# A CIN recommendation tower on eight cores: ten unread matmuls on TensorE around the end of chunk 0's layer 1

## The chip, the cores and the metric

The kernel runs on one Trainium2 chip, on eight cores, as one program with the batch divided between them: each core takes 128 of 1024 rows, and the cores exchange nothing. The time is the device time of the slowest core, in microseconds (us). Engines are named as in the profile: PE (TensorE's matmuls), PEld (its weight loads), DVE (VectorE), ACT (ScalarE), POOL (GpSimd), SP (the engine that issues most DMAs; SPq is its queue). "L948" is line 948 of the kernel.

## What is computed

For each row of the batch, 39 embedding tables give 39 vectors of 16 numbers (x). Three CIN layers follow. A layer takes every product of a field of x with a row of h (h is x in layer 0), multiplies the products by a weight matrix and applies a bias and a relu; half of the outputs is the next h, the other half is summed over the 16 numbers:

```python
z = jnp.einsum('bfd,bgd->bfgd', x, h)
cur = jax.nn.relu(jnp.einsum('bfgd,fgl->bld', z, Wr) + b[None, :, None])
if i != n - 1:
    h = cur[:, :L // 2]
    direct = cur[:, L // 2:]
```

The 256 sums and 16 dense inputs go through a small network of three matrices (272 to 512 to 256 to 1). Everything is in float32.

## The kernel before

A core's 128 rows are cut into five chunks of 16, 32, 32, 32 and 16 rows, so a chunk has 256 or 512 columns (rows x 16). For each chunk there are layers 0, 1 and 2. A layer is a list of jobs (the strings in `JOBS`, line 106): "8N2" is two tiles of 128 products, from tile 8 on, of kind N. DVE makes the products of a job with one multiplication (`product`, L820), and PE contracts each tile with its weights into the layer's own PSUM bank (`ps[0]`, `ps[1]`, `ps[2]`; `contract`, L948).

There are three kinds. An N job is contracted in float32: one matmul of a tile, which the trace records as two MATMUL instructions. An S or Q job is split into a high and a low part of type fp32r: ACT rounds the high part (`split_hi`, L620), DVE (S, L827) or POOL (Q, L565) subtracts it from the products to get the low part, and PE runs three one-pass matmuls a tile, two in the pass "hi" and one in the pass "lo". `passes` (line 212) gives the order in which PE takes the passes: a "lo" pass stands later than its "hi" pass by a lag of 1 (S) or 3 (Q) jobs. For chunk 0's layer 1, whose jobs are `0N2 2Q2 8N2 12N2 18N2 10Q2 14Q2 4N2 6S2 16Q2`, that gives, with their numbers k: 0 0N, 1 2Q hi, 2 8N, 3 12N, 4 18N, 5 2Q lo, 6 10Q hi, 7 14Q hi, 8 4N, 9 6S hi, 10 10Q lo, 11 16Q hi, 12 14Q lo, 13 6S lo, 14 16Q lo.

The work is ordered by hand, engine by engine. PE's order is: matmuls that spread chunk 0's x over the partitions (`spread`, L983 and L984), chunk 0's layer 0, the rest of the spreading, chunk 0's layer 1, chunk 1's layer 0, chunk 0's layer 2, chunk 1's layer 1, chunk 2's layer 0, and so on; the last tile of a layer 0 runs beside the first job of the layer 2 that follows (`contract_side_by_side`, L967 to L969). DVE and ACT take the jobs in the same order. During chunk 0's layer 1 they also split the weights of layers 1 and 2 (`round_w`, L612, on ACT; `split_w`, L809, on DVE), and DVE copies spread tiles out of PSUM (`copy_quad`, L884; the first of these copies, of `ps[2]`, is the first to raise `quad_copied_dve`).

Buffers of products are rings: four for N, five for Q. A product waits until PE has released the buffer (`z_used`). PE starts the program with five unread float32 matmuls of 512 columns (`WARM_UP`, L976).

From chunk 1 on, x comes in another way. POOL gathers rows of the tables (L557), SP stores them in DRAM (L462 to L465) and loads them back spread over the partitions: `x_self`, `x_shift` (L483 to L490, for layer 0) and `x_quad` (L496, for layers 1 and 2). For chunk c, SP first waits until DVE has made all products of layer 0 of chunk c-1, then for the store, then loads; the loads into `x_quad` wait for the products of layer 2 of chunk c-2.

Of the kernel before, what the change touches and what calls it, by code (L numbers as in the profile page):

```python
# [34 lines left out]
L, H = 128, 64  # L35
# [8 lines left out]
CH = max(ROWS) * D  # L44
# [94 lines left out]
SUM2_AT = (9, 8)  # L139

WARM_UP = 5

QUAD_COPIES_AT, LATE1_AT, LATE2_AT = 2, 5, 9

# [84 lines left out]
def cin_tower(nc, first_ids, ids, picks, table, dense_t, w_top1, one_row, w_top2, b_top2, w_top3,  # L229
# [5 lines left out]
    with ExitStack() as ctx:  # L235
# [6 lines left out]
        def sem(name):  # L242
            return ctx.enter_context(nc.semaphore(name))
# [43 lines left out]
        w_all = sb("w_all", [P, T0 + 2 * T1, L])  # L287
# [34 lines left out]
        ps = [pb("ps_layer0"), pb("ps_layer1"), pb("ps_layer2")]  # L322
# [33 lines left out]
        quad_copied_dve = sem("quad_copied_dve")  # L356
# [560 lines left out]
        @block.tensor  # L917
        def _(pe):
            def contract(some, c, opens=True, closes=True):

                layer = some[0].layer
                bank = ps[layer][:, 0:COLS[c]]
                if layer == 2 and c == LAST:

                    bank = last_bank2
                    pe.wait_ge(ps0_read, CHUNKS)
                elif opens and c >= 1:

                    pe.wait_ge(ps_read[layer], c)

                order = passes(some)
                for k, (j, what) in enumerate(order):
                    rows = j.parts
                    first, last = opens and k == 0, closes and k == len(order) - 1
                    if what == "whole":
                        at, terms = W_AT[layer] + j.t0, [(w_all, z_of(j, c))]
                        pe.wait_ge(z_made[NAT], j.number + 1)
                    elif what == "hi":
                        at, terms = s_at[layer, j.t0], [(w, part(z_hi, j, c)) for w in (w_hi, w_lo)]
                        if layer == 1 and c == 0:  # L940
                            pe.wait_ge(w_split_made, split_tiles.index((layer, j.t0 + j.n - 2, 2)) + 1)
                        pe.wait_ge(hi_made[j.kind], j.number + 1)
                    else:
                        at, terms = s_at[layer, j.t0], [(w_hi, part(z_lo, j, c))]
                        pe.wait_ge(lo_made[j.kind], j.number + 1)
                    tiles = [(t, w, z) for t in range(j.n) for w, z in terms]
                    for n, (t, w, z) in enumerate(tiles):
                        mm = nc.tensor.matmul(bank, w[0:rows, at + t, :], z[:, t, :],  # L948
                                              start=first and n == 0, stop=last and n == len(tiles) - 1)
                    if layer == 0 and c == 0:  # L950

                        if k == len(order) - 1:
                            mm.then_inc(z_used[NAT], len(order))
                    elif what != "hi":
                        mm.then_inc(z_used[j.kind], 1)

            def contract_side_by_side(left, c0, j, c):

                assert left.kind == j.kind == NAT and j.n == 2 and j.tx + j.n == TX and not j.turned
                z_left, z, at = z_of(left, c0), z_of(j, c), W_AT[2] + j.t0  # L960
                bank0, bank2 = ps[0][:, 0:COLS[c0]], ps[2][:, 0:COLS[c]]

                pe.wait_ge(z_made[NAT], left.number + 1)
                if c >= 1:
                    pe.wait_ge(ps_read[2], c)
                pe.wait_ge(z_made[NAT], j.number + 1)
                nc.tensor.matmul(bank0, w_all[0:LEFT, left.t0, :], z_left[:, 0, :], start=False, stop=True)  # L967
                nc.tensor.matmul(bank2, w_all[LEFT:P, at + 1, :], z[LEFT:P, 1, :], start=True, stop=False)
                nc.tensor.matmul(bank2, w_all[:, at, :], z[:, 0, :], start=False, stop=False  # L969
                                 ).then_inc(z_used[NAT], 2)  # L970

            pe.wait_ge(w0_made, 1)

            for _ in range(WARM_UP):
                nc.tensor.matmul(ps[1][:], w_all[:, 0, :], w_all[:, 0:CH // L, :].rearrange("p t l -> p (t l)"),  # L976
                                 start=True, stop=True)

            def spread(bank, k0, n):

                for i in range(n):
                    to = bank[:, i * COLS[0]:(i + 1) * COLS[0]]
                    nc.tensor.matmul(to, pick(k0 + i), x_hi, start=True, stop=False)  # L983
                    mm = nc.tensor.matmul(to, pick(k0 + i), x_lo, start=False, stop=True)  # L984
                return mm

            pe.wait_ge(picks_made, 1)
            pe.wait_ge(x_hi_made, 1)
            pe.wait_ge(x_lo_made, 1)
            spread(self_ps, 0, 1).then_inc(self_spread, 1)  # L990
            for j, bank in zip(jobs[0][0], shift_banks):
                last_spread = spread(bank, PICK_SHIFT + j.t0, j.n)

                if j.t0 == 0 or j.t0 == T0 - 1:
                    last_spread.then_inc(shift_made, 1)
            spread(z_ps[:, 0, :], PICK_QUAD, 2)
            spread(z_ps[:, 1, :], PICK_QUAD + 2, 2).then_inc(quad_made, 1)
            contract(jobs[0][0], 0)

            spread(ps[2], PICK_QUAD + 8, 2).then_inc(quad_made, 1)  # L1000
            pe.wait_ge(quad_copied_act, 1)
            spread(z_ps[:, 0, :], PICK_QUAD + 4, 2)
            spread(z_ps[:, 1, :], PICK_QUAD + 6, 2).then_inc(quad_made, 1)

            for arrived in w_in[1]:
                pe.wait_ge(arrived, 16)
            for c in range(LAST):
                contract(jobs[1][c], c)
                if c == 0:

                    for arrived in w_in[2]:
                        pe.wait_ge(arrived, 16)
                    pe.wait_ge(w_split_made, len(split_tiles))
                contract(jobs[0][c + 1][:-1], c + 1, closes=False)
                contract_side_by_side(jobs[0][c + 1][-1], c + 1, jobs[2][c][0], c)
                if c < LAST - 1:
                    contract(jobs[2][c][1:], c, opens=False)

            c = LAST - 1
            contract(jobs[2][c][1:BEFORE], c, opens=False, closes=False)  # L1020
            contract(jobs[1][LAST], LAST)
            contract(jobs[2][c][BEFORE:], c, opens=False)

            contract(jobs[2][LAST], LAST)

            pe.wait_ge(top_in, TOP_LOADS * 16)

            def top1(w, x, first=False, last=False):

                for half in range(2):
                    for m in range(HALF // P):
                        at = half * HALF + m * P
                        mm = nc.tensor.matmul(ps_hid1[half][:, m * P:(m + 1) * P], w[:, at:at + P], x,  # L1034
                                              start=first and m == 0, stop=last, skip_group_check=True)
                    if last:
                        mm.then_inc(top_made, 1)

            pe.wait_ge(r01_used, CHUNKS)  # L1040
            top1(wt1_dense, dense, first=True)
            top1(wt1[:, 0, :], sum01[:])
            pe.wait_ge(r2_used, CHUNKS)
            top1(wt1[:, 1, :], sum2[:], last=True)
            for m in range(M2 // P):
                nc.tensor.matmul(ps_hid2[:, m * B:(m + 1) * B], bt2_row[:, m * P:(m + 1) * P], ones,
                                 start=m == 0, stop=False, skip_group_check=True)

            pe.wait_ge(top_read, 2)
            for m in range(M2 // P):  # L1050
                for k in range(M1 // P):
                    mm = nc.tensor.matmul(ps_hid2[:, m * B:(m + 1) * B], wt2[:, k, m * P:(m + 1) * P],  # L1052
                                          hid1[:, k * B:(k + 1) * B], start=False, stop=k == M1 // P - 1,
                                          skip_group_check=True)
            mm.then_inc(top_made, 1)

            pe.wait_ge(top_read, 3)
            for k in range(M2 // P):
                mm = nc.tensor.matmul(ps_y, wt3[:, k:k + 1], hid2[:, k * B:(k + 1) * B], start=k == 0,
                                      stop=k == M2 // P - 1)  # L1060
            mm.then_inc(top_made, 1)
# [102 lines left out]
```

## Time and profile before

| | |
|---|---|
| median of three runs | 191.4 us (191.16 to 191.63) |
| the profiled execution's own time | 192.86 us |
| its span on the slowest core, core 7 | 191.1 us |
| spans of the other cores | 186.4 to 189.7 us |
| PE busy on core 7 | 166.8 us (87%) |
| DVE, ACT, POOL busy on core 7 | 147.7, 121.9, 148.7 us |

A span runs from a core's first instruction to its last; the profiled execution's own time also has what lies around the span, 1.76 us.
### The profile page before, as it was taken

To read this page: it belongs to the slowest core of one execution; us is meant where nothing else is said; L and a number is where in the kernel's file an instruction comes from. 1 tells how busy PE (TensorE), PEld (TensorE's weight loads), DVE (VectorE), ACT (ScalarE), POOL (GpSimd) and SP (SyncE) were. 2 spreads that over 40 slices of the span, in tenths; PEclk is the share of its full clock that TensorE was granted. 3 is DMA by queue.
4 is the path that set the end of the run, shared out by engine and by line. 5 is a ranking of instruction groups with operands and counts; after the bars stand their busy time and mean duration, and the time that the engine had idled before them with its cause. 6 is when DMAs were issued, how large, how long until landed. Compare 5 with 4: busy or idle time off the path is not lost.

```text
span 191.1 us, 2211 instructions; the slowest of 8 cores (186.4 to 191.1 us)
## 1 busy us (share of the span) xinstructions
PE 166.8 (87%) x714; PEld 119.6 (63%) x714; DVE 147.7 (77%) x172; ACT 121.9 (64%) x182; POOL 148.7 (78%) x103
## 2 busy tenths in 40 slices
PE   0077988466999999699999999999999899999995
PEld 0034875355588665346666867666668657987983
DVE  0041748988989993999997998999999688998710
ACT  2062427353989760867789569979686896699311
POOL 4646748987799998659999994997999378998900
PEclk9999699976999999799999999999999999999999
DMA  4953943899982899990899981706400700000000
GB/s 36 257 134 67 279 107 64 179 174 187 244 173 41 194 173 158 235 199 6 204 195 126 243 208 35 176 4 150 124 3 0 218 13 0 0 3 0 0 0 0
DMA packets 19462, 22.03 MB, mean 115 GB/s; under 512 B 10334, under 2 KB 12660, under 8 KB 19061
## 3 DMA queue, kind: packets, MB, share of 16 engines
q1 hardware_dynamic: 17508, 21.53, 51.0%
q0 software_dynamic: 1280, 0.33, 2.3%
q10 hardware_dynamic: 663, 0.04, 0.2%
q8 instruction: 5, 0.08, 0.2%
q14 instruction: 6, 0.05, 0.1%
HBM read 21.42 MB, written 0.43 MB: 114 GB/s over the span
## 4 chain that ended last, share of the span: by engine, by line
PE 60%; DMA 18%; POOL 7%; ACT 4%; issue 4%; SPq 3%; DVE 1%; ACTq 1%
PE ps_layer L948 52%; DMA x_shift<-x_rows 6%; POOL emb L557 5%; DMA x_quad<-w0b 4%; DMA emb<-table,table_rows 4%; DMA x_rows<-emb 3%; POOL z_loQ L565 2%; ACT h_turned L674 1%; PE ps_layer L969 1%; PE ps_layer L967 1%; DMA x_shift<-emb 1%; ACTq L627 1%; ACT z_hiQ L620 1%; PE h_straight L1052 1%; PE self_ps L1034 1%
## 5 line engine op out<-in xcount | busy, mean ns | idle before, releaser
L565 POOL TENSOR_TENSOR z_loQ<-z_pool,z_hiQ 128x1024 fp32r<-128x1024 f32 (+1 forms) x53 | 108.2, 2069 | 16.4 <-ACT z_hiQ L620 15.9
L620 ACT ACTIVATE z_hiQ<-z_pool 128x1024 fp32r<-128x1024 f32 (+1 forms) x53 | 48.6, 927 | 29.8 <-DVE z_pool L820 28.5
L948 PE MATMUL ps_layer<-z_nat,w_all 128*128 128x256 f32 (+2 forms) x146 | 57.1, 522 | 1.1 <-DVE z_nat L820 1.1
L948 PE MATMUL ps_layer<-z_hiQ,w_hi 128*128 128x512 f32 (+1 forms) x112 | 42.2, 387 | 7.1 <-ACT z_hiQ L620 7.0
L557 POOL DMA_INDIRECT emb<-table,table_rows x40 | 38.5, 961 | 9.4 <-issue 5.8
L948 PEld LDWEIGHTS ps_layer<-z_nat,w_all 128*128 128x128 f32 (+1 forms) x146 | 29.0, 206 | 16.1 <-issue 11.7
L948 PE MATMUL ps_layer<-z_hiQ,w_lo 128*128 128x512 f32 (+1 forms) x112 | 38.8, 357 | 0.0
L948 PE MATMUL ps_layer<-z_loQ,w_hi 128*128 128x512 f32 (+1 forms) x112 | 33.7, 399 | 1.5 <-POOL z_loQ L565 1.4
L948 PEld LDWEIGHTS ps_layer<-z_hiQ,w_hi 128*128 128x128 f32 x112 | 21.6, 193 | 14.1 <-issue 9.1
L948 PEld LDWEIGHTS ps_layer<-z_loQ,w_hi 128*128 128x128 f32 x112 | 20.0, 195 | 9.1 <-issue 4.3
L948 PEld LDWEIGHTS ps_layer<-z_hiQ,w_lo 128*128 128x128 f32 x112 | 21.9, 195 | 3.6 <-issue 1.0
L820 DVE TENSOR_TENSOR z_pool<-x_quad,h_straight 128x1024 f32<-128x1024 f32 (+1 forms) x20 | 22.2, 1132 | 0.5 <-issue 0.5
L827 DVE TENSOR_TENSOR z_loS<-z_ps,z_hiS 128x1024 fp32r<-128x1024 f32 (+1 forms) x19 | 20.0, 1053 | 2.5 <-ACT z_hiS L620 2.5
L620 ACT ACTIVATE z_hiS<-z_ps 128x1024 fp32r<-128x1024 f32 (+1 forms) x19 | 16.9, 891 | 7.5 <-DVE z_ps L820 6.8
L674 ACT ACTIVATE h_turned<-ps_layer,bias 32x512 f32<-32x512 f32 (+1 forms) x32 | 18.9, 592 | 0.6
L820 DVE TENSOR_TENSOR z_pool<-x_quad,h_turned 128x1024 f32<-128x1024 f32 (+1 forms) x18 | 19.0, 1062 | 0.0
L820 DVE TENSOR_TENSOR z_nat<-x_quad,h_straight 128x1024 f32<-128x1024 f32 (+1 forms) x14 | 14.3, 1023 | 3.5 <-ACT h_straight L666 3.1
L976 PE MATMUL ps_layer<-w_all 128*128 128x512 f32 x10 | 6.0, 762 | 10.7 <-DVE w_all L803 10.7
L948 PE MATMUL ps_layer<-z_hiS,w_hi 128*128 128x512 f32 (+1 forms) x38 | 14.8, 395 | 0.0
L820 DVE TENSOR_TENSOR z_nat<-x_quad,h_turned 128x1024 f32<-128x1024 f32 (+1 forms) x13 | 13.9, 1089 | 0.8 <-ACT h_turned L674 0.8
L666 ACT ACTIVATE h_straight<-ps_layer,bias 64x512 f32<-64x512 f32 (+1 forms) x16 | 9.5, 597 | 6.4 <-PE ps_layer L948 6.2
L948 PE MATMUL ps_layer<-z_hiS,w_lo 128*128 128x512 f32 (+1 forms) x38 | 13.6, 362 | 0.0
(88 smaller groups left out, 180.2 us busy)
## 6 DMA issues: line engine op xcount, KB each, us to landing
x_quad<-x_rows SPq DMA_DIRECT2D x36, 192.0 KB, 13.0
w_all<-w SPq DMA_DIRECT2D x8, 320.0 KB, 6.2
x_shift<-x_rows SPq DMA_DIRECT2D x2, 936.0 KB
x_shift<-x_rows SPq DMA_DIRECT2D x3, 468.0 KB
x_quad<-x_rows SPq DMA_DIRECT2D x12, 96.0 KB, 2.5
x_quad<-x_rows SPq DMA_DIRECT2D x12, 64.0 KB, 14.0
emb<-table,table_rows POOLq DMA_INDIRECT x40, 6.1
x_shift<-x_rows SPq DMA_DIRECT2D x2, 312.0 KB
```

What stands on the lines that cost most here:

```text
L557: nc.gpsimd.indirect_dma_start(out=emb[c][:, m * D:(m + 1) * D], out_offset=None, in_=table, in_offset=bass.IndirectOffsetOnAxis(ap=rows.b ...
L565: nc.gpsimd.tensor_tensor(part(z_lo, j, c), z_of(j, c), part(z_hi, j, c).bitcast(F32), ALU.subtract).then_inc(lo_made[PSPLIT], 1)
L620: nc.scalar.activation(part(z_hi, j, c), z_of(j, c), ACT.Copy).then_inc(hi_made[j.kind], 1)
L627: act.dma_start(x_nat[row0:row0 + fields, :].rearrange("f (b d) -> f b d", d=D), emb[0][0:fields * ROWS[0], m * D:(m + 1) * D]).then_inc(x ...
L666: relu = nc.scalar.activation(h_of(layer, c)[0][half * H:(half + 1) * H, 0:COLS[c]], ps[layer][0:H, 0:COLS[c]], ACT.Relu, bias=bias[0:H, l ...
L674: relu = nc.scalar.activation(h_of(layer, c)[1][k * R:(k + 1) * R, 0:COLS[c]], ps[layer][g, 0:COLS[c]], ACT.Relu, bias=bias[g, layer:layer ...
L820: nc.vector.tensor_tensor(z_of(j, c), x[0:j.parts], other[0:j.parts, 0:COLS[c]].rearrange("p (o n) -> p o n", o=1).broadcast_to([j.parts, ...
L827: nc.vector.tensor_tensor(part(z_lo, j, c), z_of(j, c), part(z_hi, j, c).bitcast(F32), ALU.subtract).then_inc(lo_made[DSPLIT], 1)
L948: mm = nc.tensor.matmul(bank, w[0:rows, at + t, :], z[:, t, :], start=first and n == 0, stop=last and n == len(tiles) - 1)
L967: nc.tensor.matmul(bank0, w_all[0:LEFT, left.t0, :], z_left[:, 0, :], start=False, stop=True)
L969: nc.tensor.matmul(bank2, w_all[:, at, :], z[:, 0, :], start=False, stop=False).then_inc(z_used[NAT], 2)
L976: nc.tensor.matmul(ps[1][:], w_all[:, 0, :], w_all[:, 0:CH // L, :].rearrange("p t l -> p (t l)"), start=True, stop=True)
```

## The change

Ten float32 matmuls of 256 columns are added on PE; they write `ps[2]`, and nobody reads what they write. In chunk 0's layer 1, two stand ahead of pass 6 (10Q hi) and two ahead of pass 7 (14Q hi). Six stand behind chunk 0's layer 1, ahead of PE's waits for layer 2's weights and of chunk 1's layer 0. As they write `ps[2]`, PE gets a wait, ahead of chunk 0's layer 1, for DVE's copy of that bank. No other engine's program changes.

```diff
+BUSY_IN = {6: 2, 7: 2}
+BUSY_TO_SHIFT = 6
...
                 order = passes(some)
                 for k, (j, what) in enumerate(order):
+                    if layer == 1 and c == 0 and k in BUSY_IN:
+                        keep_busy(ps[2], BUSY_IN[k])
...
+            def keep_busy(bank, n):
+
+                for _ in range(n):
+                    nc.tensor.matmul(bank[:, 0:CH // 2], w_all[:, 0, :],
+                                     w_all[:, 0:CH // 2 // L, :].rearrange("p t l -> p (t l)"),
+                                     start=True, stop=True)
...
             for arrived in w_in[1]:
                 pe.wait_ge(arrived, 16)
+
+            pe.wait_ge(quad_copied_dve, 1)
             for c in range(LAST):
                 contract(jobs[1][c], c)
                 if c == 0:
 
+                    keep_busy(ps[2], BUSY_TO_SHIFT)
                     for arrived in w_in[2]:
                         pe.wait_ge(arrived, 16)
```

## Rows read from the trace of the kernel before

**Rows 1.** Span of each core and its mean granted clock.
```profile
core 0: 186.9 us, clock 0.963
...
core 3: 189.7 us, clock 0.955
...
core 5: 188.5 us, clock 0.973
...
core 7: 191.1 us, clock 0.964
```

**Rows 2.** Chain that ended last on core 7: start, us, what.
```profile
61.49 11.26 DMA x_shift<-x_rows
```

**Rows 3.** Chain that ended last on core 3.
```profile
46.21 0.64 ACT z_hiQ L620
...
46.98 8.09 PE ps_layer L948 x24
...
56.76 26.66 PE ps_layer L948 x114
```

**Rows 4.** PE's waits on core 3, 51 to 182 us: us, times, longest.
```profile
PE ps_layer L967 <- DVE z_nat L820: 0.6, 1, 0.6
```

**Rows 5.** Timeline of PE, core 3: start, length, what, [idle before <-releaser].
```profile
39.02 0.36 PE L948 MATMUL ps_layer<-z_hiQ,w_hi 128*128 128x256 f32 x1 [1.47 <-ACT z_hiQ L620]
...
40.16 1.03 PE L948 MATMUL ps_layer<-z_nat,w_all 128*128 128x256 f32 x4
40.84 0.47 PE L948 MATMUL ps_layer<-z_hiS,w_hi 128*128 128x256 f32 x1
...
46.98 0.55 PE L948 MATMUL ps_layer<-z_hiQ,w_hi 128*128 128x256 f32 x1 [5.08 <-ACT z_hiQ L620]
...
49.26 2.70 PE L948 MATMUL ps_layer<-z_nat,w_all 128*128 128x512 f32 x4
```

**Rows 6.** Core 3 by stretch: us, PE busy (x), PEclk, DMA share, GB/s.
```profile
40.00:44.00 4.00, 1.90 (x13) 1.00 0.96 186
44.00:47.00 3.00, 0.01 (x1) 0.51 1.04 154
47.00:48.00 1.00, 1.00 (x5) 0.50 1.04 235
...
50.00:51.00 1.00, 1.00 (x3) 0.55 1.03 246
...
77.00:149.00 72.00, 72.00 (x277) 1.00 0.61 133
```

**Rows 7.** Page of core 7, costliest groups: the warm-up matmuls.
```profile
L976 PE MATMUL ps_layer<-w_all 128*128 128x512 f32 x10 | 6.0, 762 | 10.7 <-DVE w_all L803 10.7
```

**Rows 8.** Timeline of PE, core 7.
```profile
38.44 1.91 PE L948 MATMUL ps_layer<-z_nat,w_all 128*128 128x256 f32 x4
39.79 0.78 PE L948 MATMUL ps_layer<-z_hiS,w_hi 128*128 128x256 f32 x1
...
44.86 0.55 PE L948 MATMUL ps_layer<-z_hiQ,w_hi 128*128 128x256 f32 x1 [3.48 <-ACT z_hiQ L620]
...
78.12 0.47 PE L948 MATMUL ps_layer<-z_hiQ,w_hi 128*128 128x512 f32 x1 [1.80 <-ACT z_hiQ L620]
```

**Rows 9.** Timeline of all engines, core 7: DVE's rows.
```profile
26.36 0.69 DVE L884 COPY x_quad<-ps_layer 128x512 f32<-128x512 f32 x1 [3.17 <-PE ps_layer L984]
...
50.97 0.68 DVE L820 TENSOR_TENSOR z_nat<-x_quad,h_straight 128x512 f32<-128x512 f32 x1
```

**Rows 10.** Core 7 by stretch: columns as in rows 6.
```profile
44.00:47.00 3.00, 2.14 (x10) 0.56 1.04 201
...
78.00:79.00 1.00, 0.88 (x3) 0.75 1.06 236
...
81.00:82.00 1.00, 1.00 (x2) 0.55 0.88 216
```

**Rows 11.** Timeline of PE, core 5.
```profile
77.13 0.47 PE L948 MATMUL ps_layer<-z_hiQ,w_hi 128*128 128x512 f32 x1 [1.11 <-ACT z_hiQ L620]
```

## The prediction

> **What bounds the kernel now.** I read the spans first [rows 1]: core 7 ends last, core 3 1.4 us earlier, core 0 4.2 us earlier. So several kinds of core are candidates for the end, and the chain of each was read. On core 7 the chain runs through the load of chunk 2's `x_shift`, which starts at 61.49 us and takes 11.26 us [rows 2]; PE stands still for it, 1.80 us ahead of 78.12 us [rows 8]. There the end is set by DMA, and PE has time to spare before 78 us. On core 3 the chain is another: ACT's high part of the last job of chunk 0's layer 1 (16Q, ended at 46.85 us) releases PE at 46.98 us, and from there on the chain is PE, piece after piece [rows 3]. PE waited once in 51 to 182 us, for 0.6 us [rows 4], and was busy for all 72 us of 77 to 149 us at full clock [rows 6]. There, anything that PE does more after 46.98 us is paid in full.
>
> The third view is PE's timeline around the change on core 3 [rows 5]. It shows three places. Ahead of pass 6 (10Q hi, 39.02 us) PE waits 1.47 us. Ahead of 16Q hi (46.98 us) it waits 5.08 us. Ahead of chunk 1's layer 0 (49.26 us) the row has no wait at all: what the change fills there is not an idle stretch on this core. The last view is the granted clock: 1.00 in 40 to 44 us, 0.51 in 44 to 47 us, in which PE did next to nothing, 0.50 in 47 to 48 us, and 0.55 in 50 to 51 us, so that it came back at about 50.9 us [rows 6].
>
> **What one added matmul costs.** A float32 matmul is two MATMUL records: the five of the warm-up stand as x10 [rows 7]. The nearest rows are the four records of 4N in the same layer, with the same 128x256 shape: from 40.16 to 40.84 us on core 3 [rows 5], 0.68 us for four, 0.17 us a record at full clock [rows 6]. On core 7 the same four took from 38.44 to 39.79 us at half clock [rows 8], 1.35 us, 0.34 us a record.
>
> **The two ahead of pass 6.** Four records, 0.68 us at full clock, 1.35 us at half. The wait of 1.47 us that ends at 39.02 us takes either [rows 5]: nothing on the path. Without that wait it would be 0.68 us on PE.
>
> **The two ahead of pass 7.** No wait stands there, so passes 7 to 10 move later by 0.68 us, 1.35 us at half clock. Behind them comes the wait of 5.08 us on core 3 [rows 5], 3.48 us on core 7 [rows 8], for a high part that ACT makes from DVE's products; it does not move, as neither waits for passes 7 to 10 there (the fourth Q product and the first S product need no release of a ring of five, or of `z_ps` by PE). Nothing on the path.
>
> **The six ahead of chunk 1's layer 0.** Twelve records: 12 x 0.17 = 2.04 us at full clock, 12 x 0.34 = 4.08 us at half. On core 3 they would start at 49.26 us. By 50.9 us about 4.8 records are done at half clock, and the other 7.2 take 1.22 us: the layer starts at 52.1 us, 2.86 us later. But the 1.64 us until 50.9 us that PE spent on the layer at half clock were worth only 0.82 us, so the delay is 2.04 us. As long as the clock's rise stays where it is, the cost is the time at full clock, wherever the slow stretch lies. Nothing hides it on core 3.
>
> **What queues behind them.** The added matmuls issue no DMA and raise no semaphore. ACT's relu of layer 1 waits for 16Q lo, ahead of the six. The relus of layer 0 of chunk 1 come later by the same 2.04 us as PE itself. DVE's first product that needs a buffer of chunk 1's layer 0 is 4N of chunk 0's layer 2, at 50.97 us on core 7 [rows 9]; the buffer comes free about then after the change, and DVE's work is ahead of PE's. SP's loads for chunk 2 wait for DVE's products of layer 0, and POOL's gathers for its own work, so neither queue moves: chunk 2's `x_shift` comes when it came.
>
> **The new wait** for the copy of `ps[2]`: the copy is done at 27.05 us on core 7 [rows 9], and DVE makes the layer's first product, for which PE waits anyway, behind it. Cost nothing; with no such cover, it would be the 0.69 us of the copy.
>
> **What the clock may give back.** The passes of layer 1 and the start of layer 0 ran from 46.98 to 50.9 us at half clock on core 3; that is 3.9 us worth 1.95 us. The bounds of the gain are nothing and 1.95 us. (Below nothing is not possible by more than a few tenths: more matmuls don't lower the clock in any row.) I take 0.1 us, near the lower end: the four added matmuls leave 4.4 of the 5.08 us idle, and core 7, which idled only 3.48 us, had a mean clock of 0.56 in 44 to 47 us [rows 8, 10].
>
> The Trainium skill, page "TensorE: Matmul & The Clock Gate", section "What's actually happening", says "the default state is throttled, and activity releases the throttle". Read as a promise for this change, it would have PE at full clock from 46.98 us on, and the sum would be 2.04 - 1.95 = +0.1 us. The first rival below is that case.
>
> **The sum.** On core 3: 2.04 - 0.1 = +1.9 us, span 189.7 to 191.6 us. On core 7 the 1.80 us of idle time takes the 2.04 us but 0.2 us. And more: after that idle time the clock fell in the second from 78 us (0.75) and came back shortly before 82 us (0.55) [rows 10], about 3.4 us at half speed, 1.7 us lost. With PE busy up to 78.3 us that does not come: -1.5 us, 189.6 us. So in this execution core 3 would take over, at 191.6 us against 191.1 us. The three timed runs, though, are 1.46 us under the profiled 192.86 us. With the 1.76 us around the span, 191.4 us is a span of 189.6 us: that of a core like 3, not like 7. So I add the 1.9 us to the median: **193.3 us**, its own range 192.6 to 194.0 us.
>
> **Rivals.**
> - *The clock is held.* Enough activity in the layer, and layer 1's end and what follows run at full clock. For it: the wait ahead of pass 6 is filled by half, and passes 7 to 10 reach further into the long wait. Against: over 4 us of idle time remain. It gives 191.4 + 0.1 = 191.5 us.
> - *The late load ends the run (faster).* If in the timed runs too the last core is one like core 7, and no PE-bound core starts late, then the added matmuls only move PE's own work into the idle time at 78 us and save the fall of the clock there. This decides if no PE-bound core ends above 187.6 us before (187.6 + 2.04 = 189.6). Core 0 (186.9) would come to 188.9 us, core 5 with 1.11 us idle [rows 11] to 189.4 us, core 7 to 189.6 us: 1.5 us less than 191.1 us, so 189.9 us. Against: core 3 at 189.7 us, in the one execution shown.
> - *One core hands over to another.* The run ends on a core like 7 before and on one like 3 after, as in the sum on the profiled execution: +0.5 us, 191.9 us, at the edge of what can be told from no change.
>
> **Chances.** Forecast 0.60; clock held 0.10; late load 0.15; handing over 0.15, half of it beyond the bound. A measurement of this kernel can tell some 0.3% from no change, 0.57 us, so "same" is 190.8 to 192.0 us. Slower 0.60 + 0.07 = 0.67, same 0.10 + 0.08 = 0.18, faster 0.15. The range goes from 191.0 us, which takes in the held clock and the handing over and leaves out most of the late-load case, to 194.0 us, the upper end of the forecast (2.04 us and 0.5 us of scatter between executions).
>
> **What would show it.** Twelve MATMUL records of the new line between 16Q lo and chunk 1's layer 0, some 2 to 4 us from first to last, with no wait behind them; PE's wait for 16Q hi still over 3 us, with a clock of 0.50 after it; no wait of PE at 78 us on a core like 7, and 1.00 there. Wrong would be: PE waiting for chunk 1's first product behind the six (they were hidden), a clock of 1.00 from 44 to 51 us on the cores that end last, or a last core whose chain runs through chunk 2's `x_shift` and not through PE.

## The result and the profile after

Four timed runs of each kernel gave 193.43 us after (193.19 to 193.83) and 191.36 us before (191.16 to 191.63): a ratio of 1.0105 [1.0083, 1.0128], slower by 2.07 us. The profiled execution of after took 193.24 us, with a span of 191.4 us on core 5, which ends last. That of before took 192.86 us, 1.5 us above the median of its kernel, so the two profiles lie only 0.38 us apart; what the change costs is read from cores of one kind below. Every kernel has some executions in which one die falls behind at a lower clock or the whole is over 1.5% above its fastest, and all ratios and means here leave them out. Line numbers are 4 to 16 higher than before (POOL's L569 for L565, PE's L954 for L948); L988 is the new matmul.

The cores first: span and mean granted clock of each core of after.

```profile
core 0: 190.1 us, clock 0.990
core 1: 187.1 us, clock 0.991
...
core 5: 191.4 us, clock 0.973
...
core 7: 191.1 us, clock 0.982
```

Against the clocks of before, 0.955 to 0.981 ([rows 1] has four of them), that of most cores is higher, and the run is longer: a lower clock is not what costs the time. The page of after gives the chain's shares by engine:

```profile
PE 74%; issue 8%; ACT 6%; DMA 5%; DVE 5%; ACTq 1%; SPq 0%; DVEq 0%
```

and the page of before, whose last core waited for a load:

```profile
PE 60%; DMA 18%; POOL 7%; ACT 4%; issue 4%; SPq 3%; DVE 1%; ACTq 1%
```

The last core now ends a chain of PE; DMA is 5% of it. The chain itself on core 5 of after (start, us, what):

```profile
45.11 2.48 PE ps_layer L954 x10
47.59 4.46 PE ps_layer L988 x12
52.05 4.82 PE ps_layer L954 x14
...
58.55 26.63 PE ps_layer L954 x114
...
87.30 31.95 PE ps_layer L954 x122
```

The twelve records of L988 stand in the chain, nothing beside them. The comparable core of before is core 4, which like core 5 here ran the first 6 us behind 16Q hi at half clock:

```profile
43.47 9.08 PE ps_layer L948 x24
...
54.23 26.63 PE ps_layer L948 x114
...
82.98 31.95 PE ps_layer L948 x122
```

Take the distance from 16Q hi to the piece of 114: 54.23 - 43.47 = 10.76 us before, 58.55 - 45.11 = 13.44 us after, so 2.68 us more. Behind that the pieces are equal to 0.01 us (26.63 and 31.95). On a core like this all of the loss on PE's way arises between 45 and 58 us. (Core 5 also reached 16Q hi 1.64 us later than core 4 did; before, cores reached it at 41.8 to 47.0 us, so this is scatter between cores.)

PE's timeline on core 5 of after shows the three places of [rows 5] (start, length, what, idle before and its releaser):

```profile
35.51 1.03 PE L988 MATMUL ps_layer<-w_all 128*128 128x256 f32 x4
37.15 0.36 PE L954 MATMUL ps_layer<-z_hiQ,w_hi 128*128 128x256 f32 x1 [0.61 <-issue]
...
37.70 1.03 PE L988 MATMUL ps_layer<-w_all 128*128 128x256 f32 x4
38.38 0.47 PE L954 MATMUL ps_layer<-z_hiQ,w_hi 128*128 128x256 f32 x1
...
45.11 0.55 PE L954 MATMUL ps_layer<-z_hiQ,w_hi 128*128 128x256 f32 x1 [4.34 <-issue]
...
47.38 4.67 PE L988 MATMUL ps_layer<-w_all 128*128 128x256 f32 x12
51.89 1.88 PE L954 MATMUL ps_layer<-z_nat,w_all 128*128 128x512 f32 x4
```

The two ahead of pass 6 left 0.61 us of the wait that was 1.47 us [rows 5]; the wait ahead of 16Q hi still stands, at 4.34 us. The row at 51.89 us has no wait: PE is not held up behind the six. By stretch (us, PE busy, then PEld, DVE, ACT, POOL, granted clock, DMA share, GB/s), core 5 of after:

```profile
44.00:45.00 1.00, 0.00 (x0) 0.00 (x0) 0.91 (x2) 0.64 (x2) 0.74 (x1) 0.71 1.21 196
45.00:51.00 6.00, 5.89 (x19) 5.20 (x20) 4.83 (x6) 3.66 (x7) 3.77 (x3) 0.50 1.06 221
51.00:52.00 1.00, 1.00 (x5) 0.83 (x5) 0.61 (x2) 0.97 (x3) 0.85 (x2) 0.88 0.95 240
```

The clock fell in the wait and was at the lower level, 1.2 GHz, through layer 1's end, as in [rows 6]. Core 1 of after is one of those that ran there at full clock, and it gives the price of the six at that level:

```profile
44.55 2.75 PE L988 MATMUL ps_layer<-w_all 128*128 128x256 f32 x12
47.13 1.88 PE L954 MATMUL ps_layer<-z_nat,w_all 128*128 128x512 f32 x4
```

From 44.55 to 47.13 us is 2.58 us, **0.215 us a record**. The prediction had 0.17.

### The profile page after: what moved, and what is told of

It is laid out like the page before. It is cut to its first block, busy times and chain, and to the rows that moved or that the text cites. A ratio compares the mean times of both kernels' runs of the same rounds, so it can differ in the third digit from the quotient of the medians.

```text
span 191.4 us, 2252 instructions; the slowest of 8 cores (187.1 to 191.4 us)
## 1 busy us (share of the span) xinstructions
PE 168.9 (88%) x734; PEld 122.3 (64%) x734; DVE 147.8 (77%) x172; ACT 121.7 (64%) x182; POOL 148.8 (78%) x103
## 4 chain that ended last, share of the span: by engine, by line
PE 74%; issue 8%; ACT 6%; DMA 5%; DVE 5%; ACTq 1%; SPq 0%; DVEq 0%
PE ps_layer L954 64%; DMA x_quad<-w0b 4%; DVE w_lo L813 3%; PE ps_layer L988 2%; ACT w_hi L616 2%; PE ps_layer L973 2%; PE ps_layer L975 1%; ACT h_turned L678 1%; ACT z_hiQ L624 1%; DVE z_nat L824 1%; PE h_straight L1068 1%; ACT z_hiQ L638 1%; PE self_ps L1050 1%; PE ps_layer L1050 1%; ACTq L631 1%
## 5 line engine op out<-in xcount | busy, mean ns | idle before, releaser
L569 POOL TENSOR_TENSOR z_loQ<-z_pool,z_hiQ 128x1024 fp32r<-128x1024 f32 (+1 forms) x53 | 108.3, 2069 | 16.4 <-ACT z_hiQ L624 15.9
L954 PE MATMUL ps_layer<-z_nat,w_all 128*128 128x256 f32 (+2 forms) x146 | 54.6, 503 | 1.1 <-DVE z_nat L824 1.1
L954 PE MATMUL ps_layer<-z_hiQ,w_hi 128*128 128x512 f32 (+1 forms) x112 | 41.8, 383 | 5.3 <-issue 5.0
L954 PE MATMUL ps_layer<-z_hiQ,w_lo 128*128 128x512 f32 (+1 forms) x112 | 38.1, 351 | 0.0
L954 PEld LDWEIGHTS ps_layer<-z_nat,w_all 128*128 128x128 f32 (+1 forms) x146 | 27.6, 196 | 15.0 <-issue 10.8
L954 PE MATMUL ps_layer<-z_loQ,w_hi 128*128 128x512 f32 (+1 forms) x112 | 33.4, 397 | 1.4 <-POOL z_loQ L569 1.4
L954 PEld LDWEIGHTS ps_layer<-z_hiQ,w_hi 128*128 128x128 f32 x112 | 21.4, 191 | 11.9 <-issue 7.0
L954 PEld LDWEIGHTS ps_layer<-z_loQ,w_hi 128*128 128x128 f32 x112 | 19.8, 194 | 8.9 <-issue 4.5
L954 PEld LDWEIGHTS ps_layer<-z_hiQ,w_lo 128*128 128x128 f32 x112 | 21.4, 191 | 3.8 <-issue 1.2
L954 PE MATMUL ps_layer<-z_hiS,w_hi 128*128 128x512 f32 (+1 forms) x38 | 14.3, 383 | 0.0
L954 PE MATMUL ps_layer<-z_hiS,w_lo 128*128 128x512 f32 (+1 forms) x38 | 13.3, 357 | 0.0
## 6 DMA issues: line engine op xcount, KB each, us to landing
x_quad<-x_rows SPq DMA_DIRECT2D x36, 192.0 KB, 12.1
```

The source lines that it names most:

```text
L569: nc.gpsimd.tensor_tensor(part(z_lo, j, c), z_of(j, c), part(z_hi, j, c).bitcast(F32), ALU.subtract).then_inc(lo_made[PSPLIT], 1)
```

## The experiments

They ran on four chips, always beside the kernel before, which took 191.5 to 191.7 us there (medians). The slowest core is a maximum over eight and scatters, so each run is told in two ways: the ratio of the slowest core's time to that of the kernel before, with its interval, and the mean of the eight cores' spans, beside that of the kernel before in the same comparison (uncertain by 0.1 to 0.2 us). None of these kernels changes what is computed.

| experiment | ratio [95%] | mean span, us | before, us |
|---|---|---|---|
| four only | 1.0029 [0.9987, 1.0071] | 188.04 | 188.06 |
| four only, repeated | 1.0031 [0.9997, 1.0066] | 187.89 | 188.01 |
| six only | 1.0073 [1.0032, 1.0113] | 189.54 | 188.06 |
| the change, repeated | 1.0054 [1.0020, 1.0089] | 189.34 | 187.97 |
| four and twelve | 1.0196 [1.0143, 1.0248] | 191.94 | 188.06 |
| twelve in the wait | 1.0013 [0.9968, 1.0059] | 188.18 | 188.06 |
| POOL relieved, from before | 1.0050 [1.0020, 1.0080] | 189.16 | 188.01 |
| twelve in the wait, POOL relieved | 1.0106 [1.0064, 1.0148] | 189.18 | 188.01 |
| the same, gathers kept in place | 1.0054 [1.0013, 1.0095] | 188.05 | 187.97 |
| POOL relieved from before, gathers in place | 1.0016 [0.9977, 1.0056] | 188.31 | 187.97 |
| the former but one, with early rows | 1.0088 [1.0052, 1.0125] | 187.94 | 187.83 |
| early rows, from before | 1.0027 [1.0002, 1.0053] | 188.00 | 187.83 |

**Which part costs: the four or the six.** The first theory is the prediction's: the six are paid on PE, the four cost nothing. The rivals: the four delay the rings, or layer 1, and cost too; or the price follows the clock, so that it is that of half clock.

```diff
-BUSY_TO_SHIFT = 6
+BUSY_TO_SHIFT = 0
```

> Theory 'paid in full': the two matmuls ahead of pass 6 and the two ahead of pass 7 lie ahead of waits, so without the six this takes 191.4 us less 0 to 0.2 us for a clock that falls later: 191.2 to 191.5 us, ratio 0.999 to 1.001. Rival 'rings': the four move passes 7 to 10 later and so hold back DVE and ACT; then part of the change's +2.07 us is theirs, 0.3 to 0.9 us: 191.7 to 192.3 us. Rival 'clock': the four keep the clock up through layer 1 by themselves: up to 1.9 us less, 189.5 to 190.8 us.

```diff
-BUSY_IN = {6: 2, 7: 2}
+BUSY_IN = {}
```

> Theory 'paid in full': 12 records of 0.17 us on a PE that does not wait behind them: +2.0 us, 193.3 to 193.6 us, ratio 1.0100 to 1.0115, as with all ten. Rival 'rings': under 193.1 us, as the four are missing. Rival 'clock': the four saved something, so without them it is more than 193.9 us.

```diff
-BUSY_TO_SHIFT = 6
+BUSY_TO_SHIFT = 12
```

> Twelve in place of six ahead of chunk 1's layer 0. Theory 'paid in full': another 2.04 us, 195.4 to 195.6 us, ratio 1.021 to 1.022; at the most 0.4 us less, as the cores that wait at 78 us for a load take a part. Rival 'half clock' (the price is what they take at the clock of that stretch, 0.34 us a record): most of the second six run after the rise, so 195.4 us as well on cores that rise early, but the first six already cost 4.1 us on late ones: over 196.5 us. Rival 'hidden by the load' (PE would wait for chunk 1's x_shift anyway): under 194.5 us.

Four alone left the mean span where it was (188.04 against 188.06 us); six alone brought 1.48 us, and the second six 191.94 us, 2.4 us above six only and 2.6 us above the change as repeated. Both parts were then run again.

> The four alone once more, as the first time left 0.999 to 1.007. Theory 'paid in full': no change, 0.998 to 1.002, mean of the cores' spans within 0.2 us of before. Rival 'rings': 1.002 to 1.005 and a mean 0.3 us or more above before.

> The changed kernel once more, beside the others on one chip. Theory 'paid in full': 2.04 us on cores that run on PE, less on cores that wait for a load at 78 us: +1.5 to +2.0 us on the mean of the cores' spans, ratio of the times 1.007 to 1.012. Rival 'half clock': +2.5 us or more on the mean.

The four again: 187.89 against 188.01 us. The change again: 189.34 against 187.97 us, 1.4 us, less than the 1.5 to 2.0 us expected; its ratio, 1.0054, is about half of the first 1.0105, and that of six only, 1.0073, lay under its range too. So on the mean the loss is that of the six, and the four cost nothing. On the slowest core the four are less clear: each run alone is not told from no change, but taken together the two ratios are some 1.003 [1.000, 1.006] (an estimate from their intervals), the ratio that the rival "rings" gave for the second run, though not its mean. Against it stands that the change, with the four, was no slower than six only. The second six cost about 2.5 us, the 2.58 us that core 1 of after shows, and the first six less, 1.4 to 1.5 us here and 1.9 us in the first comparison (190.0 us in four runs against 188.15 us in the one execution shown of before). A half-clock price for all of it, some 5 us, is ruled out. The first six find some slack, the second six none.

What that slack is, the timelines show. Take the distance from the start of 16Q hi to that of the first 512-column high pass behind chunk 0's layer 2 (at some 61 us). In before it is 17.62 us on cores 4 and 5, which were at half clock until 49 us, and 16.48 to 16.52 us on cores 0, 6 and 7, where the clock came back earlier (core 6: 0.72 in 44 to 50 us). After the change it is 20.30 us on cores 2 and 5, of the first kind, and 18.68 us on core 4, also at 0.72 in 44 to 50 us: 2.7 and 2.2 us more. Cores of the second kind got 0.4 us of the 2.58 us for nothing. The rows show where. The last low passes ahead of that high pass are four records; on core 4 of after they take 0.66 us to the next start:

```profile
62.86 0.83 PE L954 MATMUL ps_layer<-z_loQ,w_hi 128*128 128x256 f32 x4
63.52 0.40 PE L954 MATMUL ps_layer<-z_hiQ,w_hi 128*128 128x512 f32 x1
```

On cores 6 and 7 of before they take 0.88 and 1.02 us. PE waited among them for POOL's low part, 0.22 us on core 6, though the row, in which four records are merged, names no wait; the six took that wait's place. The rest, some 0.15 us, is the clock: from its means in 47 to 50 us (0.90 and 0.88), it was at the lower level for 3.2 us behind 16Q hi on core 6 of before and for 2.9 us on core 4 of after. And where a core waits for chunk 2's `x_shift` anyway, more is hidden: core 0 of after still stands 1.74 us for it,

```profile
78.78 0.47 PE L954 MATMUL ps_layer<-z_hiQ,w_hi 128*128 128x512 f32 x1 [1.74 <-ACT z_hiQ L624]
```

**What a held clock is worth.** The change spends its longest filler where no wait is, and leaves the long wait empty. This one fills the wait: two each ahead of passes 6 and 7, eight ahead of 16Q hi (pass 11), none ahead of chunk 1.

```diff
-BUSY_IN = {6: 2, 7: 2}
-BUSY_TO_SHIFT = 6
+BUSY_IN = {6: 2, 7: 2, 11: 8}
+BUSY_TO_SHIFT = 0
```

> The six are gone, and eight stand ahead of pass 11 (16Q hi), in the wait that was still 4.3 us after the change: 16 records, 2.72 us at full clock, leaving 1.6 us idle. Theory 'paid in full' says that they cost nothing, as they end before 16Q hi is there, and that what the clock gives back is up to 1.95 us on cores that run on PE: 189.5 to 191.3 us, with the clock at 1.00 from 43 to 50 us on most cores. Rival 'the late load ends the run': the PE-bound cores get faster but the last core is then one that waits for chunk 2's x_shift at 78 us, so 191.0 to 191.4 us. Rival 'half clock': where the clock has fallen before, the eight take 5.4 us, over the wait, and it is slower: over 191.9 us.

The clock did as hoped. The traced execution took 193.82 us, as its core 4 ended late (192.0 us); what is read here is the stretch up to 61 us. On core 5 the timeline of PE has the filler inside the wait, which it leaves at 0.90 us, and behind it passes at the speed of full clock:

```profile
39.85 3.62 PE L988 MATMUL ps_layer<-w_all 128*128 128x256 f32 x16
44.37 0.36 PE L954 MATMUL ps_layer<-z_hiQ,w_hi 128*128 128x256 f32 x1 [0.90 <-ACT z_hiQ L624]
...
48.38 0.50 PE L954 MATMUL ps_layer<-z_hiQ,w_hi 128*128 128x512 f32 x1 [0.17 <-ACT z_hiQ L624]
...
60.53 0.51 PE L954 MATMUL ps_layer<-z_loQ,w_hi 128*128 128x256 f32 x2 [0.30 <-POOL z_loQ L569]
60.88 0.39 PE L954 MATMUL ps_layer<-z_hiQ,w_hi 128*128 128x512 f32 x1
```

The granted clock was 1.00 in all of 44 to 50 us there (same columns as above; core 5):

```profile
44.00:50.00 6.00, 5.26 (x20) 3.18 (x21) 4.97 (x7) 3.95 (x8) 3.84 (x4) 1.00 1.05 238
```

and only core 0 of the eight was below 1.00 in that stretch. The time: 188.18 against 188.06 us, a ratio of 1.0013. The same distance as above says why: 60.88 - 44.37 = 16.51 us at full clock. Core 6 of "four only", at half clock for part of it, takes 61.16 - 44.63 = 16.53 us:

```profile
44.63 0.55 PE L954 MATMUL ps_layer<-z_hiQ,w_hi 128*128 128x256 f32 x1 [4.39 <-ACT z_hiQ L624]
...
60.15 1.17 PE L954 MATMUL ps_layer<-z_loQ,w_hi 128*128 128x256 f32 x4
61.16 0.40 PE L954 MATMUL ps_layer<-z_hiQ,w_hi 128*128 128x512 f32 x1
```

```profile
44.00:50.00 6.00, 5.37 (x19) 4.03 (x20) 4.97 (x6) 3.95 (x8) 3.88 (x4) 0.72 1.07 262
```

Two clocks, one length, and POOL sets it in both: at 0.72 too, the four low records at 60.15 us take 1.01 us instead of 0.66, so PE waits 0.35 us among them. At 1.00 PE only waits more: 0.17 us at 48.38 us for ACT's high part (0.17 to 2.65 us on all eight cores, at 48 to 51 us) and 0.28 to 0.33 us at 60 to 63 us for POOL's low part (on seven of eight). With the time by which their successors come late, the waits are larger: core 1 of after, at 1.00 throughout, took 17.74 us for the same distance with the six in it, so without them PE needs some 15.2 us, and 16.51 us hold 1.3 us of waiting. So a core that POOL was holding already gets no faster. Cores 4 and 5 of before, at half clock until 49 us, were not held (17.62 us); against them the distance is 1.1 us shorter. The chain of waits on core 5 of this run names the cover, POOL, which from 48 us on does low parts and gathers in turn without a break:

```profile
48.41 2.38 POOL z_loQ L569
...
50.93 0.96 POOL emb L561
...
51.90 1.28 POOL z_loQ L569
...
59.18 1.31 POOL z_loQ L569
...
60.53 20.11 PE ps_layer L954 x70
```

The Trainium skill, page "TensorE: Matmul & The Clock Gate", section "What's actually happening", which the prediction weighed, says that activity releases the throttle: this run agrees (1.00 against 0.72). A gain of time does not show here.

**Is POOL the cover.** If so, less work for POOL ahead of 60 us lets the clock pay. The first Q job of chunk 1's layer 0 becomes an N job, whose products need no low part.

```diff
-        "0N2 2Q2 4N2 6N1"
+        "0N2 2N2 4N2 6N1"
```

> No added matmuls; in chunk 1's layer 0 the job 2Q becomes 2N, so POOL (2.4 us) and ACT (1.1 us) have one piece less ahead of layer 2 and PE's work stays about the same (two tiles: 6 records of 0.23 us as Q, 4 of 0.33 us as N). Theory 'POOL takes the gift' (the six passes of POOL from 48 us on end only at 60 to 61 us, so PE can't be earlier there than that, whatever its clock): with the clock still low from 43 to 50 us PE itself is the bound up to 61 us, so no change: within 0.3% of before, mean of the cores' spans 188.0 us within 0.4. Rival 'POOL was the bound before as well': 1 us or more less on the mean of the cores.

> The eight matmuls ahead of pass 11 and the four of the change, no six, and 2N for 2Q in chunk 1's layer 0. Theory 'POOL takes the gift': the clock stays at 1.00 from 43 to 50 us and PE no longer waits for POOL's low part at 60 us (a wait of 0.3 us on five cores of the run with eight in the wait), so the mean of the cores' spans falls by 0.7 to 1.7 us against before, to 186.4 to 187.4 us; the slowest core falls by less, as cores that wait for chunk 2's x_shift at 77 us stay where they are: 190.0 to 191.4 us. Rival 'the clock gives nothing' (the half clock hits only work that has time to spare elsewhere): mean of the cores 188.0 us within 0.4, and the wait at 60 us is found in another place.

(An N job of 512 columns takes PE 4 x 0.43 us and a Q job 6 x 0.23 us, by the prices that the rows of after show, so this also adds 0.3 us on PE, which the expectation, with 0.33 us a record, did not count.) Both were slower by 1.2 us on the mean, for a reason of their own: gathers stand between POOL's jobs by count, so with one job less a gather slid behind POOL's idle time, at 83 us, and POOL's last jobs came late. Core 1 of the first of the two, POOL and then PE:

```profile
80.62 2.37 POOL L565 TENSOR_TENSOR z_loQ<-z_pool,z_hiQ 128x1024 fp32r<-128x1024 f32 x1 [2.51 <-ACT z_hiQ L620]
83.15 0.96 POOL L557 DMA_INDIRECT emb<-table,table_rows  x1 [0.15 <-issue]
```

```profile
110.16 0.73 PE L948 MATMUL ps_layer<-z_loQ,w_hi 128*128 128x512 f32 x2 [0.32 <-POOL z_loQ L565]
```

These two say nothing on the question. With the count mended they were run again, with the twelve in the wait and, as a control, from the kernel before without them.

```diff
-GATHERS_AFTER = (2, 2, 2) + (1,) * 15
+GATHERS_AFTER = (2, 2, 2, 2) + (1,) * 13
```

> As the kernel with 2N for 2Q and eight matmuls in the wait, but the gather that came behind the removed POOL piece now stands one place earlier (behind 16Q), so that all later gathers are behind the same pieces as before; in the first version one gather slid behind POOL's idle time at 78 us and PE waited for POOL at 110 and 115 us. Theory 'POOL takes the clock's gift at 60 us': no wait at 60, 110 or 115 us, and the mean of the cores' spans falls to 186.4 to 187.4 us against 188.0 us before; the slowest core by less, 190.0 to 191.5 us of device time, as cores that wait for chunk 2's x_shift at 77 us do not move. Rival 'PE has other covers': mean 187.7 to 188.3 us and new waits elsewhere between 50 and 148 us.

> 2N for 2Q in chunk 1's layer 0 with the gathers kept in place, no added matmuls. Theory 'POOL takes the clock's gift': with the low clock from 43 to 50 us PE itself is no faster, so mean of the cores' spans within 0.3 us of before (188.0 us) and time within 0.3%. Rival 'POOL was the bound before': mean 187.3 us or less.

No wait for POOL remained at 60, 110 or 115 us, so the slid gather had been the reason. With the clock held, the distance fell to 15.81 or 15.82 us on five cores (0, 2, 5, 6, 7); in the control it was 16.41 to 16.72 us on five (1, 4 to 7), at 0.57 to 0.70 in 44 to 47 us, and longer on the other three. So with POOL out of the way the held clock does win some 0.6 to 0.9 us up to 61 us, and POOL was the cover: without relief the held clock left 16.51 us, relief without the clock 16.4 us and more, both together 15.8 us. But the mean span stayed, outside the 186.4 to 187.4 us expected: 188.05 against 187.97 us, and the control 188.31. PE came earlier to 75 to 79 us and waited there, 0.56 to 1.93 us on six of eight cores, for chunk 2's `x_shift`. Core 6, chain and then timeline:

```profile
43.25 7.85 DMA emb<-table,table_rows
...
52.18 4.55 DMA x_rows<-emb
...
59.69 12.00 DMA x_shift<-x_rows
...
76.65 5.06 PE ps_layer L954 x14
```

```profile
76.65 0.47 PE L954 MATMUL ps_layer<-z_hiQ,w_hi 128*128 128x512 f32 x1 [1.35 <-ACT z_hiQ L624]
```

**Can the load come earlier.** Chunk 2's rows are gathered first, so that store and load could start sooner.

```diff
-GATHERS_AFTER = (2, 2, 2, 2) + (1,) * 13
+GATHERS_AFTER = (3, 3, 0, 2) + (1,) * 13
```

> As the second relieved kernel (2N for 2Q, four and eight added matmuls in the waits, no six), with two of chunk 2's gathers one place earlier (three behind each of POOL's first two pieces, none behind the third), so that the last is issued some 2 us earlier. Theory 'three covers in a row' (clock, then POOL at 60 us, then chunk 2's x_shift at 76 us): if the rows land earlier by as much, PE's waits of 0.6 to 1.9 us at 76 to 79 us shrink and the mean of the cores' spans falls by 0.5 to 1.5 us against before, to 186.5 to 187.5 us, the time to 190.0 to 191.2 us. Rival 'the DMA queues are full' (they are busy to 0.9 and more from 36 to 53 us): the rows land when they landed, mean 187.8 to 188.3 us.

```diff
-GATHERS_AFTER = (2, 2, 2) + (1,) * 15
+GATHERS_AFTER = (3, 3, 0) + (1,) * 15
```

> The kernel before with the two gathers earlier alone: no added matmuls, 2Q as it was. Theory 'three covers in a row': cores that wait for x_shift at 76 us gain up to 1 us, the others stay at PE's half clock: mean of the cores' spans 0 to 0.6 us lower, time within 0.4% of before. Rival 'the DMA queues are full': no change on either.

Core 5 of the first of the two, chain:

```profile
42.06 8.35 DMA emb<-table,table_rows
...
52.77 5.13 DMA x_rows<-emb
...
60.97 11.43 DMA x_shift<-x_rows
```

Beside the chain of core 6 above: the gather started 1.2 us earlier (42.06 against 43.25 us) and took 0.5 us longer, so the rows were there 0.7 us earlier, at 50.4 us. SP then took longer to issue the store (1.87 us for L467, against 0.60), the store itself took 5.13 us against 4.55, and the load started later than there, not earlier. This pair is an unfavourable one. Over the six cores of each run whose chain shows the gather, it started 1.7 us earlier on the mean and the rows were there 1.4 us earlier, but the load started only 0.2 us earlier. PE waited for it 0.31 to 2.81 us on six of eight cores. The DMA engines were busy throughout: their share was 1.04 in 42 to 53 us on core 5, in this run as in before; that this is what held the rows back is argued, not shown. Means of 187.94 and 188.00 against 187.83 us, ratios above 1. No version was faster than the kernel before.

## Why the prediction was right, and where its terms were off

- **The six are paid on PE.** Right in kind, wrong in size. Shown: six alone cost, four alone don't, and no wait stands behind the six on any core up to 66 us. The step that was mis-sized is the one on what an added matmul costs: 0.17 us a record, 2.04 us for twelve. Measured at full clock: 0.215 us, 2.58 us. At half clock it is 0.43 us: on core 5 of after the twelve took 4.51 us (47.38 to 51.89, more than the 2 to 4 us named as a sign); with 0.50 until 51 and 0.88 in 51 to 52 us, the last 0.65 us were at full clock, three records, and the other nine took 3.86 us. The error lies in how [rows 5] was read. I took the four records of 4N from 40.16 us to the start of the next pass, 40.84 us. But that pass is of another type (fp32r), and its first record starts ahead of the end of the one before it. The next rows of the same timeline show it, on core 3 of before:

```profile
41.15 0.28 PE L948 MATMUL ps_layer<-z_hiS,w_lo 128*128 128x256 f32 x1
41.27 0.28 PE L948 MATMUL ps_layer<-z_hiS,w_hi 128*128 128x256 f32 x1
```

  Records of that pass follow at 0.12 us (41.15, 41.27), but the first at 40.84 us is followed only at 41.15 us, 0.31 us later. The missing 0.19 us belong to 4N: 0.68 + 0.19 = 0.87 us for four, 0.217 a record. The price is to be read from the first start of the group to the second start behind it, less one step, or from a run of like records.
- **All of the 2 us show up.** The sum assumed that nothing covers the six on the core that decides. That held for cores such as 5 (2.68 us more), not for those whose clock came back earlier (2.2 us) or that wait for a load at 78 us. So +1.9 us came near the +2.07 us measured because the price was 0.5 us too low and the cover was left out, two errors of opposite sign; that the number came so close is luck in part. In the repeat the ratio was 1.0054, some 1.0 us, and the mean rose by 1.4 us.
- **The four are hidden.** Right on PE's path: 0.61 us of the wait ahead of pass 6 were left, not 0.79, as four records took 0.86 us; and 4.34 us of the wait ahead of 16Q hi. Doing them alone leaves the mean span as it was; on the slowest core some 0.3% are not excluded.
- **The new wait costs nothing.** Ahead of layer 1's first matmul PE waits 0.51 us for DVE's product on cores 0, 1, 3 and 5 of after, as on cores 0, 3 and 5 of before, and four only, which has the new wait too, has the mean span of before.
- **The clock gives back 0 to 1.95 us, taken as 0.1.** The value taken is not contradicted (the four alone moved the mean by no more than 0.1 us); the bound was far too wide for the time. I had worked it out as if all time at half clock were PE's to win. With the clock held through 44 to 50 us by "twelve in the wait", the mean span was 0.1 us longer than before: the distance was 16.5 us, which POOL allowed some cores before as well, and only against cores like 4 and 5 of before was that 1.1 us less. With POOL relieved the held clock won 0.6 to 0.9 us there, and the load then took that back. The rival itself, all ten and a held clock, came about on single cores only: core 1 of after and cores 5 and 7 of the change repeated, at 1.00 through 44 to 50 us, took 17.74 to 18.06 us against 18.7 to 20.3 us on most others, and their spans (187.1, 188.3 and 186.6 us) are among the shortest, in part as 16Q hi came early there. With the six in place PE and not POOL comes last (the four low records take 0.66 or 0.67 us on all eight cores of after), and there the clock does pay up to 61 us. Whether 191.5 us could be reached so was not tried.
- **The last core is PE-bound after.** Right in the one execution profiled: 74% PE in the chain, against 60% with a load before. That pair of executions is the rival "one core hands over to another", as the prediction's sum on it said: 191.1 to 191.4 us, core 7 to core 5, for the 191.1 to 191.6 us of the sum. That the timed runs of before ended on a core like 3 was inferred from their time, and no trace shows it. The rival in which a late load ends the run needed PE-bound cores to stay below 189.6 us; core 5 ended at 191.4 us. Core 7 ended only 0.3 us before it, on a chain that still runs through that load, and core 0 still waits for it, which the sign "no wait of PE at 78 us" had not expected; the clock stayed at 1.00 there.
- **What stays open.** Why the slowest core with the clock held is no better, at times a little worse, at the same mean. In the traced executions of "twelve in the wait", of its relieved version with gathers in place and of that with early rows, the last core (4, 3 and 5; 191.3 to 192.0 us) waited 1.93 to 2.81 us for chunk 2's load and then ran some 3.4 us at half clock, as core 7 does in [rows 10]. Cores that waited about as long and kept the clock ended earlier (188.9 us after 2.73 us, 189.8 us after 1.78 us). That this sets the maximum was not tried on its own. Nor was the load taken out of the way, so that it is the last of the covers is not shown.

## What to carry to other kernels

Filler on an engine is free only inside a wait that is longer than it; one record ahead of work that is ready costs its full price on that engine. Before a higher clock is counted as gain, look who delivers next: here three covers stood behind each other (ACT and DVE at 48 us, POOL at 60 us, a load at 76 us), and taking POOL's away only showed the next. A row in which several records are merged can hide such a wait: compare its length to the next start with that of the same row where nothing is waited for (1.01 against 0.66 us). Read the price of an operation from many like rows in a run, not from the start of a neighbour of another type.

## What the runs showed of the hardware that was not expected

- Where the type changes from float32 to fp32r, the trace starts the first record of the new type some 0.19 us early (0.31 us to its successor instead of 0.12, at 256 columns and full clock), and its length says so too: 0.47 us against 0.28.
- A float32 record of 256 columns takes 0.215 us at full clock, an fp32r one 0.12 us.
- A mean clock of 0.72 instead of 1.00 in 44 to 50 us cost nothing up to 61 us where POOL delivered next (16.53 against 16.51 us); half clock until 49 us did cost 1.1 us (17.62 us).
- Gathers started 1.7 us earlier (mean of six cores), with a DMA share of 1.04, had their rows there 1.4 us earlier, and the load behind them started 0.2 us earlier.
